# Layer norms of a six-stage transformer kernel, rewritten so that each step is done for all tokens before the next

**Profiler page.** One profiled execution on the slowest core, in us unless ns is written; L12 is line 12 of the kernel. 1 busy time (PEld: TensorE's weight loads), 2 busy tenths in 40 slices (PEclk: granted clock), 3 DMA queues, 4 the chain that ended last, 5 costly groups with the idle time before them and its releaser, 6 DMA issues. The chain is left out here.

```text
span 4395.4 us, 151802 instructions
## 1 busy us (share of the span) xinstructions
PE 4076.7 (93%) x66856; PEld 2997.6 (68%) x66856; DVE 3413.3 (78%) x4235; ACT 2584.6 (59%) x3022; POOL 2918.9 (66%) x3425
## 2 busy tenths in 40 slices
PE   8999969999999999999968888799999999999997
PEld 5655557777787777777733333577877777787775
DVE  5636568887888897898568884788888888888884
ACT  3424436666666666667427775366666667666663
POOL 2202158888888888888524441688888888888883
PEclk8989989999999999999969998899999999999998
DMA  4304322333233232232100000323232233333221
GB/s 143 127 10 137 108 88 78 78 87 83 70 81 93 77 82 74 77 88 74 39 11 1 1 1 1 98 77 91 80 82 74 80 85 83 85 84 83 73 68 35
DMA packets 164545, 316.97 MB, mean 72 GB/s; under 512 B 38760, under 2 KB 42480, under 8 KB 156848
## 3 DMA queue, kind: packets, MB, share of 16 engines
q1 hardware_dynamic: 153520, 241.18, 20.4%
q0 software_dynamic: 10368, 66.06, 4.7%
HBM read 92.03 MB, written 20.05 MB: 25 GB/s over the span
## 5 line engine op out<-in xcount | busy, mean ns | idle before, releaser
L696 PE MATMUL psum<-loc_w_hl,loc_z_lo 128*128 128x512 f32 x1152 | 515.5, 447 | 33.5 <-DMA loc_w_hl<-parted 24.6
L1097 POOL TENSOR_TENSOR loc_prob<-loc_prob,loc_recip 128x1024 f32<-128x1024 f32 x192 | 365.9, 1906 | 179.6 <-DVE loc_recip L1219 177.8
L942 ACT ACTIVATE loc_sq<-psum 128x1024 f32<-128x1024 f32 x192 | 197.0, 1026 | 478.6 <-PE psum L698 473.6
L1079 POOL TENSOR_TENSOR loc_rc_k<-loc_rc_k,loc_rs_k 128x1024 f32<-128x1024 f32 x192 | 454.7, 2368 | 21.8 <-DVE loc_rs_k L1196 21.8
L1182 DVE TENSOR_REDUCE loc_ssq<-loc_sq 128x16 f32<-128x1024 f32 x384 | 463.9, 1208 | 4.3 <-POOL loc_rn L1075 4.3
L698 PE MATMUL psum<-loc_w_hl,loc_z_hi 128*128 128x512 f32 x1152 | 460.5, 400 | 4.6 <-issue 4.6
L697 PE MATMUL psum<-loc_w_hl,loc_z_hi 128*128 128x512 f32 x1152 | 460.2, 400 | 0.1
L1079 POOL TENSOR_TENSOR loc_rc_q<-loc_rc_q,loc_rs_q 128x1024 f32<-128x1024 f32 x192 | 460.2, 2397 | 0.0
L793 PE MATMUL psum<-loc_PT,loc_V 64*64 64x32 f32 x24576 | 409.7, 221 | 14.9 <-issue 14.4
L793 PEld LDWEIGHTS psum<-loc_PT,loc_V 64*64 64x64 f32 x24576 | 386.3, 136 | 41.0 <-issue 17.7
L813 PEld LDWEIGHTS psum<-loc_outT,loc_wo 128*128 128x128 f32 x3072 | 383.5, 197 | 24.5 <-issue 7.9
(11 more groups left out here) (198 smaller groups left out, 9803.3 us busy)
## 6 DMA issues: line engine op xcount, KB each, us to landing
loc_V<-loc_V SPq DMA_DIRECT2D x1152, 128.0 KB
loc_V<-loc_V SPq DMA_DIRECT2D x672, 64.0 KB
loc_w_hl<-parted POOLq DMA_DIRECT2D x36, 1024.0 KB, 8.0
parted<-moe_halves POOLq DMA_DIRECT2D x18, 1024.0 KB, 5.2
moe_spread<-moe_gates SPq DMA_DIRECT2D x64, 256.0 KB, 4.1
moe_raw<-in_wqkv POOLq DMA_DIRECT2D x18, 512.0 KB, 5.9
moe_w<-in_moe_w SPq DMA_DIRECT2D x32, 256.0 KB, 3.4
loc_wo<-in_wo SPq DMA_DIRECT2D x12, 512.0 KB, 3.5
```

The costliest lines, as they stand in the source:

```text
L696: pe.matmul(M.bank[bank + g], z_lo[:, r, tokens], w_hl[:, k, 0, cols], start=True, stop=False)
L1079: pool.tensor_tensor(rc, rc, rs[:, :], ALU.add).then_inc(added, 1)
L1097: pool.tensor_tensor(both, both, spread_heads(recip[:, :], 2 * WINDOW), ALU.mult).then_inc(p_ready, 1)
```

**Timings so far.**

- median of 3 runs: 4388.34 us
- profiled execution, its own time: 4397.17 us
- its span: 4395.4 us
- TensorE matmul busy: 4076.7 us (93%)
- VectorE busy: 3413.3 us (78%)
- ScalarE busy: 2584.6 us (59%)
- GpSimd busy: 2918.9 us (66%)
- granted TensorE clock, mean: 0.957

**Computes.**

```python
def _layernorm(x, axis=-1, eps=1e-05):
    m = jnp.mean(x, axis=axis, keepdims=True)
    v = jnp.var(x, axis=axis, keepdims=True)
    return (x - m) / jnp.sqrt(v + eps)

# x: (4 sequences, 512 tokens, 128 features), float32
x = x + 0.5 * _L0_ffn_ref(_layernorm(x), ...)    # 8 experts, gated
x = x + _L0_attn_ref(_layernorm(x), ...)         # linear attention
x = x + 0.5 * _L0_ffn_ref(_layernorm(x), ...)
x = x + 0.5 * _L1_ffn_ref(_layernorm(x), ...)    # 6 layers of local attention and a gated FFN
x = x + _L1_attn_ref(_layernorm(x), ...)         # full attention, two softmaxes mixed
x = x + 0.5 * _L1_ffn_ref(_layernorm(x), ...)
```

**Modification.** Each layer norm now does all 4 means (4 banks of PSUM in place of 2), all 4 squares (a buffer of 4 sequences in place of 2), all 16 columns of variance, then one inverse square root of 128x16 elements in place of four of 128x4, and after it all 4 spreads and all 4 scalings. A variance matmul now has 32 moving columns where it had 1, and the inverse root reads its input from PSUM with a stride of 32. The spreads write into the banks that held the means. The waits for buffers to come free go away.

```diff
+    WIDE = 32
-        sq = sb("sq", [P, 2, T])
-        var, rstd, tmp = (sb(n, [P, SEQS, TILES]) for n in ("var", "rstd", "tmp"))
+        sq = sb("sq", [P, SEQS, T])
+        var, rstd, tmp = (sb(n, [P, SEQS * TILES]) for n in ("var", "rstd", "tmp"))
-        MEAN, VAR, RSTD = M.bank[0:2], M.bank[2:4], M.bank[4:6]
+        MEAN, VAR, RSTD = M.bank[0:4], M.bank[4], M.bank[0:4]
 ...
         @block.tensor
         def _(pe):
-            def spread(s):
-                pe.wait_ge(step, NEWTON * (s + 1))
-                if s >= 2:
-                    pe.wait_ge(out_ready, s - 1)
+            for s in range(SEQS):
+                pe.matmul(MEAN[s], M.mean_w[:, :], src[:, seq(s)], start=True, stop=True).then_inc(mean_full, 1)
+            for s in range(SEQS):
+                pe.wait_ge(squared, s + 1)
                 for i in range(TILES):
-                    mm = pe.matmul(RSTD[s % 2][:, i * P:(i + 1) * P], rstd[:, s, i:i + 1].broadcast_to([P, P]),
+                    c = (s * TILES + i) * WIDE
+                    mm = pe.matmul(VAR[:, c:c + WIDE], sq[:, s, i * P:(i + 1) * P], M.mean_w[:, 0:WIDE], start=True, stop=True)
+            mm.then_inc(var_full, 1)
+            pe.wait_ge(step, NEWTON)
+            for s in range(SEQS):
+                for i in range(TILES):
+                    c = s * TILES + i
+                    mm = pe.matmul(RSTD[s][:, i * P:(i + 1) * P], rstd[:, c:c + 1].broadcast_to([P, P]),
                                    M.ident[:, :], start=True, stop=True)
                 mm.then_inc(rstd_full, 1)
-            for s in range(SEQS):
-                if s >= 2:
-                    pe.wait_ge(centred, s - 1)
-                pe.matmul(MEAN[s % 2][:, :], M.mean_w[:, :], src[:, s * T:(s + 1) * T],
-                          start=True, stop=True).then_inc(mean_full, 1)
-            for s in range(SEQS):
-                pe.wait_ge(squared, s + 1)
-                if s >= 2:
-                    pe.wait_ge(step, NEWTON * (s - 1))
-                for i in range(TILES):
-                    mm = pe.matmul(VAR[s % 2][:, i:i + 1], sq[:, s % 2, i * P:(i + 1) * P], M.mean_w[:, 0:1],
-                                   start=True, stop=True)
-                mm.then_inc(var_full, 1)
-                if s >= 1:
-                    spread(s - 1)
-            spread(SEQS - 1)
 ...
         @block.vector
         def _(dve):
+            for s in range(SEQS):
+                dve.wait_ge(mean_full, s + 1)
+                dve.tensor_tensor(dst[:, seq(s)], src[:, seq(s)], MEAN[s], ALU.subtract).then_inc(centred, 1)
+            dve.wait_ge(var_full, 1)
+            inverse_sqrt(dve, step, 0, VAR.rearrange("p (c w) -> p c w", w=WIDE)[:, :, 0], var[:, :], rstd[:, :], tmp[:, :],
+                         ALU.add, LN_EPS)
+            if shifted is not None:
+                dve.wait_ge(opened, 2)
+            for s in range(SEQS):
+                dve.wait_ge(rstd_full, s + 1)
 ...
-            for s in range(SEQS):
-                dve.wait_ge(var_full, s + 1)
-                inverse_sqrt(dve, step, NEWTON * s, VAR[s % 2][:, 0:TILES], var[:, s, :], rstd[:, s, :], tmp[:, s, :],
-                             ALU.add, LN_EPS)
-                if s >= 1:
-                    scale(s - 1)
-            scale(SEQS - 1)
```

More of the change, by code:

```diff
@@ L102, in _ @@
+        seq = lambda s: slice(s * T, (s + 1) * T)
         @block.tensor
         def _(pe):
-            def spread(s):
-                pe.wait_ge(step, NEWTON * (s + 1))
-                if s >= 2:
-                    pe.wait_ge(out_ready, s - 1)
+            for s in range(SEQS):
+                pe.matmul(MEAN[s], M.mean_w[:, :], src[:, seq(s)], start=True, stop=True).then_inc(mean_full, 1)
+            for s in range(SEQS):
+                pe.wait_ge(squared, s + 1)
                 for i in range(TILES):
-                    mm = pe.matmul(RSTD[s % 2][:, i * P:(i + 1) * P], rstd[:, s, i:i + 1].broadcast_to([P, P]),
+                    c = (s * TILES + i) * WIDE
[6 more added lines that the diff above has]
+                    mm = pe.matmul(RSTD[s][:, i * P:(i + 1) * P], rstd[:, c:c + 1].broadcast_to([P, P]),
@@ L140, in _ @@
                 act.wait_ge(centred, s + 1)
-                if s >= 2:
-                    act.wait_ge(var_full, s - 1)
-                act.activation(sq[:, s % 2, :], dst[:, s * T:(s + 1) * T], ACT.Square).then_inc(squared, 1)
+                act.activation(sq[:, s, :], dst[:, seq(s)], ACT.Square).then_inc(squared, 1)
         @block.vector
         def _(dve):
[L147 to L155, removed]
             for s in range(SEQS):
                 dve.wait_ge(mean_full, s + 1)
-                dve.tensor_tensor(dst[:, s * T:(s + 1) * T], src[:, s * T:(s + 1) * T], MEAN[s % 2][:, :],
-                                  ALU.subtract).then_inc(centred, 1)
+                dve.tensor_tensor(dst[:, seq(s)], src[:, seq(s)], MEAN[s], ALU.subtract).then_inc(centred, 1)
+            dve.wait_ge(var_full, 1)
+            inverse_sqrt(dve, step, 0, VAR.rearrange("p (c w) -> p c w", w=WIDE)[:, :, 0], var[:, :], rstd[:, :], tmp[:, :],
+                         ALU.add, LN_EPS)
             if shifted is not None:
@@ L163, in _ @@
             for s in range(SEQS):
-                dve.wait_ge(var_full, s + 1)
-                inverse_sqrt(dve, step, NEWTON * s, VAR[s % 2][:, 0:TILES], var[:, s, :], rstd[:, s, :], tmp[:, s, :],
-                             ALU.add, LN_EPS)
-                if s >= 1:
-                    scale(s - 1)
-            scale(SEQS - 1)
+                dve.wait_ge(rstd_full, s + 1)
+                if shifted is None:
+                    dve.tensor_tensor(dst[:, seq(s)], dst[:, seq(s)], RSTD[s], ALU.mult).then_inc(out_ready, 1)
+                else:
+                    dve.tensor_tensor(shifted[0:64, s, 0:T], dst[0:64, seq(s)], RSTD[s][0:64, :], ALU.mult)
+                    dve.tensor_tensor(shifted[64:P, s, 1:T + 1], dst[64:P, seq(s)], RSTD[s][64:P, :],
+                                      ALU.mult).then_inc(out_ready, 1)
 def expert_block(nc, M, W, name, layers):
```

**Forecast.** Each layer norm was taken as bound by its chain between barriers, 19.4 us in `ln3`, losing 2.0 us. Six save about 12 us, clock recovery 1 to 2 us more each; likeliest saving 14 us: 4374 us, range 4364 to 4382.

**After the run.** The kernel needs nearly the same time, 0.26% less.

The changed kernel takes 4373.36 us (median of 17 runs), the kernel before 4383.94 us over its 17 runs. The ratio is 0.9974, with a 95% interval from 0.9963 to 0.9984: about 11 us less, 7 to 16 by the interval. The profiled execution took 4373.36 us by its own time.

The account below looks back on a forecast made before the run.

Parts of the forecast that it names:

- The 14 us of saving: Whole kernel: likeliest saving, about 12 us from six layer norms plus possible clock recovery in the spreads, giving 4374 us.
- The chain between barriers: Each layer norm stands alone between barriers, so every microsecond its chain loses comes off the total; 2.0 us less in `ln3`.
- four steps of that sum for `ln3`: Variances to 562.8, one root to 565.1, spreads to 572.8, last scaling to 574.2; 2.0 us less than before.
- The variances: In `ln3`, after the last square: last 8 variance matmuls at full clock, 0.9 us, ending at 562.8.
- the fear that the wide ones would run at half clock: Layer norms: wider variance matmuls at half clock, part of the strongest way to a slower result, 4391 us; slower had chance 0.03.
- The root: In `ln3`, after the variances: one inverse root on VectorE, 11 steps as before, 2.2 us, to 565.1.
- The spreads: In `ln3`, after the root: four spreads at half clock, 7.3 us of weight loads plus 0.3 us, to 572.8.
- a possible extra of 1 to 2 us: Each layer norm: further saving should the clock come back during the longer unbroken run of spreads.
- The tail: End of `ln3`: the last scaling, in two parts, 1.4 us, to 574.2.
- the way to the other side: Wide variances at half clock and a slower following stage, 2.5 us each time beyond the saving: 4391 us; slower had chance 0.03.
- That the wider matmuls cost little: Variance matmuls: 32 columns in place of 1 should cost little, since weight loads set the pace.

**Why the prediction was right, and where its steps missed.**

The prediction was 4374 us; 4373.36 us was measured, with a ratio of 0.9974 (0.9963 to 0.9984) to the kernel before. The direction and the size hold. The way there is only in part the one that was argued, and that the figure was met so closely is in part luck. The 14 us of saving were taken off 4388.34 us, the median of three runs; the kernel before has 4383.94 us over 17 runs, so the saving measured is 11 us. And two misses that the sections below show, a stage behind that gained and steps of the sum that cancelled, do not appear in the total.

**The main cause.** The change makes TensorE's work in a layer norm two unbroken runs with one gap, and with that order the granted clock spends less time at half, in the layer norm and in the stage behind it. In the profiles the six layer norms took 106.8 us in sum in place of 120.0, and the linear attention, which the change doesn't touch and which follows the second layer norm (`ln1`), took 48.1 us in place of 55.5. That stage opened at a granted clock of 1.00 in place of 0.50 (1.2 GHz) for over 15 us, and its opening matmuls took 11.8 us in place of 19.3. Which form of `ln1` stood ahead decided it in these executions: with the change in `ln1` alone the linear attention took 48.1 us, and with the change everywhere but in `ln1` 56.1 us. Over all eight kernels profiled, once each, it took 48.1 us in the three that had the changed `ln1` whole, and 54.5 to 56.1 us in the five that didn't. The times agree in direction: on the same chip the change in `ln1` alone took 4382.12 us where the kernel before took 4398.67 us (ratio 0.9966, 0.9953 to 0.9979), and the change everywhere but in `ln1` 4389.85 us (0.9990, 0.9970 to 1.0011).

**The chain between barriers.** That a layer norm stands alone, so that what its chain loses comes off the total, held: 13.2 us in the profiles, 2.2 us on average (1.0 to 3.6), where 2.0 was worked out for `ln3` (1.8 measured). Some 1.3 of the 13.2 lie in the opening means of `ln0`, `ln4` and `ln5`, parts of which run at half clock before and after. Of the four steps of that sum for `ln3` three were off by 0.5 us or more (+1.1, -1.5, +0.5), and that they cancelled is luck:

- *The variances.* Their end was put at 6.05 us after the start, by counting 0.9 us for the last sequence from the end of its square. They ended at 7.16 us. TensorE does four means (3.5 us) and then 32 variance passes (3.65 us) in order, and it is TensorE that sets this phase, not the last square. This cost 1.1 us more than forecast. They ran at full clock in all six layer norms; the fear that the wide ones would run at half clock did not come true.
- *The root.* 2.2 us were forecast, and the gap of TensorE was 2.35 us. An operation on 16 columns took 0.17 us, on 4 columns 0.16 us, so one chain of 11 for all 16 columns takes hardly longer than one for 4.
- *The spreads.* The forecast took them at half clock to the end, 7.6 us. They took 5.2 to 6.6 us, 6.14 in `ln3`: the clock fell in the gap as expected (0.50 over the first 4.8 us of them in `ln3`), but came back before the end. This had been named as a possible extra of 1 to 2 us, not as the likely case; it was seen in all six layer norms.
- *The tail.* In `ln3` 1.4 us were forecast from the last spread to the end; it took 1.9, because the scalings in two halves (1.37 us for a sequence) are slower than 8 spreads at full clock (1.1 us), and VectorE was behind.

**The following stage.** The saving was added up with nothing for the stage behind, and the way to the other side feared that it would start slower after the longer gap, by 2.5 us each time. (To come to its 4391 us, that figure has to be set against the 2.0 us saved by each layer norm, and not added beyond them.) The opposite happened in the linear attention. With the single root split into four again, and all else kept in phases, the last three spreads stood apart at half clock (2.08 us for 8 passes against 1.1 at full clock), the linear attention took 54.6 us, and the ratio was 0.9990 (0.9976 to 1.0004). So in the profiles the merged root brings 6.6 us in the stage behind and 4.8 us in the layer norms themselves.

**What moves the clock.** After each single gap of 2.35 us the spreads ran at half clock for their first 3 us and more, and with the gap filled by matmuls the clock held at 1.00 in six layer norms of six. The Trainium skill says in "TensorE: Matmul & The Clock Gate", section "What's actually happening", that the array's clock is gated by how busy it has been recently. These rows agree. But the opening of the linear attention kept TensorE busy for 4.95 to 5.00 of every 5 us before the change and stayed at 0.50 for 14 to 17 us in five kernels, and with four separate roots the clock fell in `ln1` 0.7 us into the spreads, which had no gap ahead of them. There the measurements decide: busy time alone does not say which way the clock goes.

**That the wider matmuls cost little.** Their pace didn't change: 32 passes took 3.65 us with 32 columns and 3.63 us with one. The Trainium skill says in the same page, section "Back-to-back issue gap", that the spacing of matmuls is set by the weight load as well as by the matmul, and this trace agrees (0.114 us a pass either way). But width may not be without effect. With one column in the changed kernel the spreads took 6.4 to 6.8 us in place of 5.2 to 6.6, the linear attention 54.5 us, and the ratio was 0.9985 (0.9968 to 1.0002). The kernel before with 32 columns opened the linear attention at half clock too (55.4 us). Where it ran at full clock throughout, both the width and the phases were there; how much of it is the width's rests on one profiled execution.

**What the gap costs.** With matmuls in it that nothing reads, for 2.3 us, the clock stayed at 1.00, the spreads took 3.84 us in each layer norm and the layer norms 95.7 us in sum, 11.1 less than with the change alone. So the half clock in the spreads can be had back by work in the gap. Timed, the ratio to the kernel before was 0.9962 (0.9947 to 0.9977), which overlaps that of the change. That idle time as such takes the clock down is not shown: after the change it fell 0.3 us into the gap of `ln1` and 2.4 us after the start of the gap of `ln5`, and what stood ahead of each gap were the narrow variance matmuls.

**What stays open.** The profiles would give 20.6 us (13.2 + 7.4), more than the 7 to 16 us of the timed runs. The profiled execution of the kernel before took 4397.17 us, above the highest of its 17 timed runs (4394.8 us), and part of its 120.0 us was the clock of that execution (the same order with wide variances had 116.3). Nor do the timed runs share the gain out as the profiles do: by the medians the change in `ln1` alone saved 16.6 us, where the profile has 9.4, and the change in the other five 8.8 us with an interval that holds none, where the profile has 12.4 in the layer norms. The runs of one kernel on one chip lie up to 44 us apart, and the first local attention block alone took 1632 to 1648 us in the eight traces. Whether the linear attention opens at half clock in every execution of the kernel before, or only in those seen, can't be told from times. That the clock is what differs does not rest on single profiles: over the timed runs on one chip the mean granted clock was 0.961 in the kernel before (34 runs), 0.963 with 32 columns alone, 0.965 with the change but one column, 0.966 with four roots, and 0.970 with the gap filled; in the 17 timed runs of the change itself it was 0.967.

**What to carry to other kernels.**

An operation on 16 columns took as good as no longer than one on 4, so a chain of small dependent operations is done once on all tiles rather than once for each; but look at what the batching does to TensorE. Here one longer gap and two dense runs left the clock at full at the end, where many short waits left it at half. In all eight profiles the linear attention opened at the clock that `ln1` left ahead of the barrier, so a short block is priced with the opening of the next. Where a known gap of about 2 us splits two runs of matmuls, matmuls that nothing reads can hold the clock; here that was worth 11 us in the profile and could not be told from the change in times.

**What the runs showed of the hardware that was not expected.**

- After the change the clock fell from 1.00 to 0.50 in each of the six layer norms, 0.3 to 2.4 us after the start of a gap of TensorE of 2.35 us. In the kernel before it fell in each of the six too, 0.6 to 3.3 us after the start of a gap of 1.3 to 1.4 us; in three of them that was after TensorE had gone back to work.
- The clock can fall while TensorE is busy. With four roots it fell in `ln1` 0.7 us into the spreads, which had no gap ahead of them, and with one-column variances it fell during the variances in `ln4` and `ln5` (4.37 and 4.61 us in place of 3.65).
- Being busy did not bring the clock back at once. The opening of the linear attention, with 64-row weights and 128 columns, was busy almost without a break and stayed at 0.50 for 14 to 17 us in five kernels, while the spreads after the change, with 128 rows and 128 columns, got it back 3.0 to 5.8 us after their start.
- A clock just regained can be lost again without a long gap: with one-column variances it was back at the end of `ln1` and fell 1 us into the next stage, behind an idle time of 1.5 us.
